# Attention products of probabilities and values issued in pairs: two slots back to back in the even slots, none in the odd ones

**Trace summary.** The page is one execution under the profiler, slowest core; times in us unless marked ns, Lnnn a source line. Parts: engine busy times, 40 slices in busy tenths (PEclk is TensorE's granted clock), DMA queues, the critical chain, the costliest instruction groups (busy, mean ns, idle before and its releaser), DMA issues. The chain is left out here.

```text
span 1023.5 us, 27865 instructions
## 1 busy us (share of the span) xinstructions
PE 934.0 (91%) x9758; PEld 625.7 (61%) x9758; DVE 725.4 (71%) x1697; ACT 597.9 (58%) x1068; POOL 485.3 (47%) x1014
## 2 busy tenths in 40 slices
PE   1589999999999999999997389999999899999995
PEld 1245555555555555555543258887888788878885
DVE  5458989898898898898897478548454744484433
ACT  1348888888888888888875284236223633263312
POOL 5525777777777777777644334017000700061006
PEclk9999999999999999999998599999999999999998
DMA  1323332332322322344421120002100210011002
GB/s 44 88 78 100 104 97 74 90 86 73 97 77 77 103 77 77 98 115 124 112 66 48 35 74 1 1 12 63 52 1 12 64 53 1 12 53 43 1 2 62
DMA packets 92952, 62.62 MB, mean 61 GB/s; under 512 B 7744, under 2 KB 90816, under 8 KB 92864
## 3 DMA queue, kind: packets, MB, share of 16 engines
q1 hardware_dynamic: 85040, 54.81, 19.2%
q10 hardware_dynamic: 7824, 6.63, 2.2%
HBM read 23.66 MB, written 12.58 MB: 35 GB/s over the span
## 5 line engine op out<-in xcount | busy, mean ns | idle before, releaser
L683 DVE TENSOR_REDUCE nm<-ps_s 128x4 f32<-128x1024 f32 x256 | 312.4, 1220 | 59.6 <-PE ps_s L806 56.3
L517 ACT ACTIVATE probs<-ps_st 128x1024 f32<-128x1024 f32 x256 | 261.8, 1023 | 24.5 <-PE ps_st L793 22.7
L1181 ACT ACTIVATE silu<-ps_g 128x512 f32<-128x512 f32 x128 | 76.6, 599 | 185.9 <-PE ps_g L1368 185.6
L1293 DVE TENSOR_TENSOR hid<-silu,ps_u 128x512 f32<-128x512 f32 x128 | 87.7, 687 | 129.6 <-PE ps_u L1368 124.9
L821 PE MATMUL ps_av<-probs,vst 128*32 128x256 f32 x2048 | 164.5, 393 | 1.7 <-ACT o_aug L539 1.3
L788 PE MATMUL ps_st<-qks 64*128 64x256 bf16 x1024 | 129.4, 276 | 0.0
L1100 POOL TENSOR_TENSOR xn_lo<-xn_rows,xn_hi 128x256 fp32r<-128x256 f32 x32 | 24.1, 759 | 220.2 <-ACT xn_hi L1156 220.2
L793 PE MATMUL ps_st<-nmT,picker 64*128 64x256 bf16 x1024 | 126.6, 271 | 0.0
L1380 PE MATMUL ps_d<-wd_sb,hid 128*64 128x128 f32 x2048 | 115.3, 273 | 2.2 <-DVE hid L1293 2.2
L1380 PEld LDWEIGHTS ps_d<-wd_sb,hid 128*64 128x64 f32 x2048 | 111.5, 137 | 7.5 <-issue 5.6
L806 PE MATMUL ps_s<-qks 64*128 64x256 bf16 x1024 | 101.8, 278 | 15.2 <-DVE nm L683 13.6
(11 more groups left out here) (176 smaller groups left out, 1814.8 us busy)
## 6 DMA issues: line engine op xcount, KB each, us to landing
qks<-qk_part SPq DMA_DIRECT2D x192, 128.0 KB, 2.4
x_in<-x SPq DMA_DIRECT2D x32, 128.0 KB, 2.2
x_res<-x SPq DMA_DIRECT2D x32, 128.0 KB, 2.3
x_scratch<-x SPq DMA_DIRECT2D x32, 128.0 KB, 1.9
xn_scratch<-xn SPq DMA_DIRECT2D x32, 128.0 KB, 1.7
xn_rows<-xn_scratch SPq DMA_DIRECT2D x32, 128.0 KB, 2.2
x_rows<-x_scratch SPq DMA_DIRECT2D x32, 128.0 KB, 2.2
out<-res SPq DMA_DIRECT2D x32, 128.0 KB, 1.9
```

What stands on the lines that cost most here:

```text
L517: nc.scalar.activation(probs[:, u % 4], ps_st[u % 2][:], ACT.Exp, scale=SCALE).then_inc(exp_done, 1)
L683: dve.tensor_reduce(out=heads2[:, :, pair:pair + 2], in_=ps_s[:], axis=AX.X, op=ALU.max, negate=True).then_inc(max_done, 1)
L1181: nc.scalar.activation(silu[:, n % 2], ps_g[n % 2][:], ACT.Silu).then_inc(silu_done, 1)
L1293: dve.tensor_tensor(out=hid[:, e % NBH, it], in0=silu[:, n % 2], in1=ps_u[n % 2][:], op=ALU.mult).then_inc(hid_done, 1)
```

**Starting point.**

- time, median of 3 (lowest to highest): 1026.24 us (1025.31 to 1028.86)
- profiled execution: time, span: 1025.26 us, 1023.5 us
- mean granted TensorE clock: 0.978
- PE busy: 934.0 us (91%)
- VectorE (DVE) busy: 725.4 us (71%)
- ScalarE (ACT) busy: 597.9 us (58%)
- row maxima (DVE, 256): 312.4 us, mean 1220 ns
- exponentials (ACT, 256): 261.8 us, mean 1023 ns
- products of probabilities and values (PE, 2048): 164.5 us, mean 393 ns

**Task.**

```python
def attn(x):                       # after a layernorm of x
    h = x + positional_encoding
    q, k, v = h @ Wq + bq, h @ Wk + bk, h @ Wv + bv      # 16 heads of 8
    scores = einsum('bshd,bthd->bhst', q, k) / sqrt(8)
    attn = softmax(scores, axis=-1)
    out = einsum('bhst,bthd->bshd', attn, v) @ Wo + bo
    return layernorm(h + out) * gamma + beta
x = x + layernorm(attn(layernorm(x)))
x = x + layernorm(ffn(layernorm(x)))   # 8 experts, each takes its best 64 tokens of 256
```

**Modification.** In the even slots from 2 on, the products of slots `u - 2` and `u - 1` are issued one after the other; in slot 0 those of slots 6 and 7 of the batch before. The odd slots issue none. The number of instructions, their shapes and the order of the products among themselves stay. The waits of each product stay with it.

```diff
@@ -852,9 +852,11 @@
                                     last = nc.tensor.transpose(misc[:, t * P // 2:(t + 1) * P // 2].bitcast(BF16),
                                                                nm_part[:, t].rearrange("p f n -> p (f n)"), identb[:])
                                 last.then_inc(misc_full, 1)
-                            if u:
+                            if u and u % 2 == 0:
+                                slot_av(q, c, u - 2)
                                 slot_av(q, c, u - 1)
-                            else:
+                            if u == 0:
+                                slot_av(b1, c1, 6)
                                 slot_av(b1, c1, 7)
                             if u == 0 and live(b3, c3):
                                 pe.wait_ge(h_done, nth(b3, c3, 1, 1))
```

**Outcome.** The edit cost 1.5% of the run time.

The changed kernel takes 1041.95 us (median; 1040.32 to 1043.44) against 1026.58 us (1025.31 to 1028.86) for the kernel before on the same chip: 15.4 us more (medians of four executions each). The ratio is 1.0147, with a 95% interval of 1.0123 to 1.0171: slower, clear of the noise, by 1.5%.

The account below looks back on a forecast made before the run. TensorE, nearly always busy in attention, was held by the single score buffer until VectorE's maximum read it. Waits of 0.57 + 0.6 less 0.55 us saved made +0.6 us a step, about 19 us over 32 batches: 1044 us, between 1032 and 1053.

Parts of the forecast that it names:

- The least distance between two scores loads: Attention stage, one score buffer: 0.53 us to the maximum, 1.23 us of maximum, 0.05 us to the next permitted scores: 1.81 us.
- What is left to cover it: TensorE work after odd slots' scores against 1.81 us: slot 5 has 0.96, waits 0.85; slot 3 has 1.2, waits 0.6.
- What a pair saves: Product blocks: second of a pair 0.43 us instead of 0.57, giving back 0.14 us a pair, 0.55 us a step.
- Slots 7 and 1: Odd slots with longer projections, which should wait little for the maximum.
- The sum: Per step of eight slots: 0.57 + 0.6 - 0.55 = +0.6 us, times 32 batches about 19 us more.
- The way to the other side: Second product 0.3 us or less, maximum 0.44 us after load: waits 1.0, pairs 1.1 us or more; 1020 us; faster 7%.
- The chances: Whole kernel's time after the change: faster 7%, the same 4%, slower 89%.

**Why the prediction was right.**

The main cause of the 15.4 us (1041.95 against 1026.58 us): in the slots 3 and 5, which lose their product of probabilities and values and keep only short transposes, TensorE comes back to the scores before VectorE has read the single score buffer for the row maxima, and waits 0.47 and 0.85 us a step, where it waited 0.28 us before. With pairs in slots 4 and 6 alone, which empty just those slots, the kernel took 1049.31 us against 1025.79; with pairs in slots 0 and 2 alone, which empty slots 7 and 1 with their long projections, it took 1017.18 us. With the row maximum taken over the first 64 of the 256 keys, which cuts it from 1.22 to 0.42 us, the paired order took 996.86 us and the order before 1007.2 us. So pairing loses through the wait for the maximum and gains otherwise. The other candidate, later exponentials, is out: ScalarE waited more for its scores in the faster kernel with pairs in slots 0 and 2 (8.9 us between 200 and 500 us, 3.3 before) and no more in the slower one with pairs in slots 4 and 6 (3.2 us).

1. **The least distance between two scores loads.** The prediction had 1.81 us as the least time from one load for the scores to the next: 0.53 us to the start of the maximum, 1.23 us of maximum, 0.05 us to the load. After the change it is 1.81 us (slot 3 to 4) and 1.82 us (slot 5 to 6). Right.
2. **What is left to cover it.** For slot 5 the prediction had 0.96 us of TensorE work and a wait of 0.85 us; the trace shows 0.85 us. For slot 3 it had 1.2 us and a wait of 0.6 us; the trace shows 0.47 us. The term was mis-sized there mostly because the transposes of the normalised output now wait for VectorE to make it: they start 0.64 us after the scores load (306.14 to 306.78), not 0.41 us. (They then take 0.37 us to the next load, not 0.44.) That new delay costs nothing here, since it lies inside the longer wait for the maximum.
3. **What a pair saves.** The prediction had 0.43 us for the second product and 0.14 us saved per pair, an estimate for which it gave no working. A pair takes 1.00 us to the next load (308.28 to 309.28), a single one 0.57 us, so the second costs 0.43 us. The Trainium skill says in "TensorEngine Tiling (Array Packing)", section "Tiling Modes", that changing the tiling mode drains TensorE; by that rule, a second block of the same shape is spared the turn. The trace agrees: the weight load idles 0.41 us behind a single product or a pair alike, while between the two products of a pair it idles less than 0.1 us (308.44 to 308.52). How much of the 0.41 us is the change of mode and how much the streaming of the last products, the trace does not separate; the pair gives back only 0.14 us of it.
4. **Slots 7 and 1.** The prediction said that the long projections of these two slots cover the maximum. With pairs in slots 0 and 2 alone the scores waited 5.2 us for it between 200 and 500 us, exactly as in the kernel before, and the two pairs saved 8.6 us.
5. **The sum.** It had +0.57 + 0.6 - 0.55 = +0.6 us a step: the wait after slot 5 grown by 0.57, a new wait of 0.6 after slot 3, and four pairs' saving. With the waits as measured it is 0.57 + 0.47 - 0.55 = +0.49 us a step, times 32 batches 15.7 us, where 15.4 us were measured; the counts of maxima give 16.11 - 15.58 = +0.53 us, within their 0.1 us. The 0.13 us too much after slot 3 make 4 us in all. A part of the closeness is luck: 0.62 us times 32 is 19.8 us and would have given 1046 us, and the prediction wrote 19 and 1044.
6. **The way to the other side** was a faster kernel of 1020 us. It needed a second product of 0.3 us or less, which took 0.43 us, and a maximum that starts 0.44 us after the load; it started after 0.54 us.
7. **The chances.** The prediction gave 4% to the same time. If that means within 2% of the kernel before, it was far too little: the forecast itself (1044 against 1026 us) is 1.7% more, and the measured loss is 1.5%, slower beyond the noise but small.

**What to carry to other kernels.**

Work in an in-order queue has two uses: what it computes, and the time it fills between two instructions that must stay apart. Before merging blocks to save a turn of the tile shape, take the least distance that the single buffer imposes (here 1.8 us from one scores load to the next) and check each gap that is emptied against it. Merge where another job still fills the gap: here that gave 8.6 us, while merging everywhere cost 15.4 us.

**What the runs showed that I had not expected.**

The pipeline's fill hung on the maximum too: with the maximum 0.8 us shorter and the order as before, the first product of probabilities and values came 8.5 us earlier (63.0 to 54.5 us), nearly as much as the 10.3 us gained in the 495 us from the first product to the last.

A busy share of 100% of the matmul side was no floor. Each row is a window of 100 us: its length, then the busy time and instructions of the matmul side (PE), of the weight load, VectorE, ScalarE and GpSimd, then the clock, the DMA share and GB/s. The kernel before:

```profile
200.00:300.00 100.00, 99.94 (x1210) 53.15 (x1208) 89.53 (x199) 84.85 (x155) 74.21 (x163) 1.00 0.29 81
```

and the kernel with pairs in slots 0 and 2 alone:

```profile
200.00:300.00 100.00, 100.00 (x1232) 56.07 (x1232) 92.02 (x202) 89.43 (x158) 76.07 (x167) 1.00 0.30 83
```

Both are busy throughout, yet the second gets 22 more matmuls done in the same time at the same clock. The Trainium skill says in "Trainium Kernel Development and Optimization", section "Performance Expectations", that matmul busy time is a bad metric for how close a kernel is to the roofline, because matmuls are pipelined; the two rows agree. The busy time of the matmul side does not show the changes of the tile shape, and the idle time of the weight load (0.41 us behind each product block) does.
